# Two mixture-of-experts stages: from eight dense experts to one dense expert and 22 gathered jobs of 256 rows

**Profile.** The page is one execution under the profiler, slowest core; times in us unless marked ns, Lnnn a source line. Parts: engine busy times, 40 slices in busy tenths (PEclk is TensorE's granted clock), DMA queues, the critical chain, the costliest instruction groups (busy, mean ns, idle before and its releaser), DMA issues.

```text
span 1198.2 us, 16397 instructions
## 1 busy us (share of the span) xinstructions
PE 979.4 (82%) x5331; PEld 776.4 (65%) x5331; DVE 847.7 (71%) x2283; ACT 519.2 (43%) x971; POOL 244.2 (20%) x261
## 2 busy tenths in 40 slices
PE   4999999779999989999995578998289447498982
PEld 4788887546666667888874267997144444477972
DVE  6788888768888667887877777462564977784632
ACT  2777777126656646777761023453100101142541
POOL 1000000423322210000002012477200011004773
PEclk9999999879999979999996777999599788769996
DMA  5321221043231103221310022352500000032534
GB/s 151 108 88 53 70 93 48 1 132 107 80 103 58 54 1 108 88 70 60 113 38 1 0 59 50 49 99 63 167 1 0 1 1 0 1 92 38 98 76 130
DMA packets 74125, 76.35 MB, mean 64 GB/s; under 512 B 14788, under 2 KB 57192, under 8 KB 72008
## 3 DMA queue, kind: packets, MB, share of 16 engines
q1 hardware_dynamic: 69512, 65.59, 18.2%
q0 software_dynamic: 4544, 9.89, 5.1%
HBM read 56.85 MB, written 20.71 MB: 65 GB/s over the span
## 4 chain that ended last, share of the span: by engine, by line
PE 67%; DVE 16%; POOL 6%; issue 5%; ACT 3%; DMA 3%; SPq 1%; POOLq 0%; DVEq 0%; ACTq 0%
PE psum_all L802 5%; PE psum_all L804 5%; PE psum_all L803 5%; PE psum_all L789 5%; PE psum_all L791 5%; PE psum_all L790 5%; PE psum_all L1098 4%; PE psum_all L990 3%; PE psum_all L1010 3%; POOL sums L713 3%; PE psum_all L978 3%; DVE small L1355 3%; POOL big L701 2%; PE psum_all L773 2%; PE psum_all L762 2%
## 5 line engine op out<-in xcount | busy, mean ns | idle before, releaser
L1241 ACT ACTIVATE big<-psum_all,b1T 128x512 f32<-128x512 f32 x256 | 179.4, 701 | 85.1 <-PE psum_all L791 85.0
L730 POOL TENSOR_TENSOR rstd<-veps,mhalf 128x8 f32<-128x8 f32 x20 | 34.5, 1723 | 640.7 <-DVE veps L1362 640.7
L1241 ACT ACTIVATE bigr<-psum_all,b1T 128x512 fp32r<-128x512 f32 x192 | 133.7, 697 | 0.0
L1635 DVE CUSTOM_DVE_ANT_0 masked<-psum_all,mask_row 128x512 bf16<-128x512 f32 (+3 forms) x256 | 113.2, 486 | 24.6 <-PE psum_all L990 24.2
L1568 DVE TENSOR_TENSOR bigr<-big,bigr 128x512 fp32r<-128x512 f32 x192 | 120.8, 684 | 0.0
L1264 ACT ACTIVATE big<-psum_all 128x512 f32<-128x512 f32 (+1 forms) x192 | 89.0, 531 | 66.8 <-PE psum_all L978 66.2
L802 PE MATMUL psum_all<-bigr,w2h 128*128 128x512 f32 x256 | 103.4, 404 | 4.8 <-DVE bigr L1571 4.8
L789 PE MATMUL psum_all<-xTh,w1h 128*128 128x512 f32 x256 | 103.2, 403 | 0.0
L790 PE MATMUL psum_all<-xTl,w1h 128*128 128x512 f32 x256 | 102.8, 401 | 0.0
L791 PE MATMUL psum_all<-xTh,w1l 128*128 128x512 f32 x256 | 102.7, 401 | 0.0
L804 PE MATMUL psum_all<-bigr,w2l 128*128 128x512 f32 x256 | 101.2, 395 | 0.0
(11 more groups left out here) (258 smaller groups left out, 2133.2 us busy)
## 6 DMA issues: line engine op xcount, KB each, us to landing
big<-gates SPq DMA_DIRECT2D x16, 1024.0 KB, 4.7
w<-in_L_ffn_W_dram SPq DMA_DIRECT2D x32, 256.0 KB, 3.1
w<-in_L_ffn_moe_w_dram SPq DMA_DIRECT2D x30, 256.0 KB, 4.1
bigr<-qaug SPq DMA_DIRECT2D x16, 256.0 KB, 3.0
sums<-mask_row SPq DMA_DIRECT2D x4, 1024.0 KB, 8.9
big<-sums SPq DMA_DIRECT2D x16, 256.0 KB, 5.0
rows<-xn SPq DMA_DIRECT2D x8, 256.0 KB, 4.3
qaug<-xTh SPq DMA_DIRECT2D x6, 256.0 KB, 3.1
```

Source lines behind the costliest of these rows:

```text
L1241: act_of = lambda dst: A(dst, psum[h][:], ACT.Relu, bias=bias)
L1635: V.tensor_tensor_reduce(masked[:, k % 2, 0:w], psum[k % 3][:, 0:w], mask_row[:, T - w:T], 1.0, -3.0e38, ALU.add, ALU.max, mrow[n_ % 2][:, ...
```

**Timings so far.**

| what | value |
|---|---|
| median of 3 runs | 1199.82 us (1196.97 to 1204.03) |
| the profiled execution: its time | 1200.05 us |
| the profiled execution: its span | 1198.2 us |
| mean granted TensorE clock | 0.897 of full speed |
| PE busy | 979.4 us (82%) |
| DVE busy | 847.7 us (71%) |
| ACT busy | 519.2 us (43%) |
| POOL busy | 244.2 us (20%) |
| PE in the chain that ended last | 67% |
| stage C's experts, 445 to 641 us | PE busy 188.53 us, clock 0.97 |

**Reference program.**

```python
def _L0_ffn_ref(input_emb, W1, b1, W2, b2, Wr, br):   # E = 8 experts, H = 512, TOP_K = 2
    logits = jnp.einsum('bsd,de->bse', input_emb, Wr) + br
    route_w = jax.nn.softmax(logits, axis=-1)
    _, topk_idx = jax.lax.top_k(route_w, TOP_K)
    mask = jax.nn.one_hot(topk_idx, E, dtype=route_w.dtype).sum(-2)
    routed = route_w * mask
    routed = routed / routed.sum(axis=-1, keepdims=True)
    h = jax.nn.relu(jnp.einsum('bsd,edh->ebsh', input_emb, W1) + b1[:, None, None, :])
    expert_out = jnp.einsum('ebsh,ehd->ebsd', h, W2) + b2[:, None, None, :]
    return jnp.einsum('bse,ebsd->bsd', routed, expert_out)

x = x + 0.5 * _L0_ffn_ref(_layernorm(x), ...)     # stage A, rewritten
x = x + _L0_attn_ref(_layernorm(x), ...)          # stage B
x = x + 0.5 * _L0_ffn_ref(_layernorm(x), ...)     # stage C, rewritten
x = x + 0.5 * _L1_ffn_ref(x, ...)                 # stage D: attention, then experts with a capacity of 640 rows
x = x + _L1_attn_ref(_layernorm(x), ...)          # stage E
x = x + 0.5 * _L1_ffn_ref(x, ...)                 # stage F, as D
```

**Modification.** Stages A and C get the scheme of D and F in a new form. Expert 0 runs on all tokens (`all_first`, `all_second`, `all_evict`), with its second layer now in plain fp32 and blocks of 128x128. The tokens of the other seven are laid end to end, each expert's share rounded up to whole jobs of 256 rows; 22 jobs hold any split of the tokens. Which expert a job has is data: ACT loads its number into a register and copies that expert's weights, all of which now stay on chip, into a working buffer, whose address the matmuls know. Each job is two gathers, two transposes, 12 fp32r matmuls of 256 columns, four ReLUs, eight fp32 matmuls, a multiplication by the gate, and two scatters. The loops are unrolled. Besides, in every expert stage ACT now evicts the four turned tiles for the router ahead of their four high halves, where the two alternated.

The core of the diff; what is left out prepares the tables of jobs, loads, and removes the old loops:

```diff
...
+JOB = 256
+JB = JOB // P
+NJ = (2 * B * T + (E - 1) * (JOB - 1)) // JOB
...
+        jw2 = carve(E * FF)
+        jxg = [carve(JB * ROW).rearrange("p (i w) -> p i w", i=JB) for _ in range(3)]
...
+        wall = bigr.rearrange("p (e w) -> p e w", e=E)
+        jw = [v.rearrange("p u f -> p (u f)") for v in (w1h, w1l)]
...
+            yield "weights", (0,)
+            yield "weights", (1,)
+            yield "turn", (0,)
+            yield "bias", (3,)
+            for i in range(TB):
+                yield "all_second", (3, i)
+            yield "low", (0,)
+            yield "all_evict", (3,)
+            for j in range(NJ):
+                yield "first", (j,)
+                if j + 3 < NJ:
+                    yield "place", (j + 3,)
+                if j + 1 < NJ:
+                    yield "turn", (j + 1,)
+                    yield "low", (j + 1,)
+                yield "second", (j,)
+                if j + 4 < NJ:
+                    yield "slots", (j + 4,)
+                yield "evict", (j,)
+                if j + 2 < NJ:
+                    yield "weights", (j + 2,)
...
+                def gather(j):
+                    k = NJ * m + j
+                    pool.wait_ge(s_j["index"], k + 1)
+                    if j >= 3:
+                        pool.wait_ge(s_j["ye"], JEVICTS * m + jevict_no["evict", j - 3] + 1)
+                    for i in range(JB):
+                        pool.indirect_dma_start(jxg[k % 3][:, i], None, rows_d,
+                                                bass.IndirectOffsetOnAxis(job_take[:, j, i:i + 1], 0)).then_inc(s_jxg[k % 3], 16)
+
+                def scatter(j):
+                    k = NJ * m + j
+                    if j == 0:
+                        pool.wait_ge(s_m0, 32 * (no + 1))
+                    if k >= 2:
+                        pool.wait_ge(s_jsum[k % 2], 16 * JB * (k // 2))
+                    pool.wait_ge(s_j["ye"], JEVICTS * m + jevict_no["evict", j] + 1)
+                    for i in range(JB):
+                        pool.indirect_dma_start(sums_d, bass.IndirectOffsetOnAxis(job_put[:, j, i:i + 1], 0),
+                                                jy[k % 2][:, i], None).then_inc(s_jsum[k % 2], 16)
+
+                pool.wait_ge(s_rows, 16 * (B + 2) * (no + 1))
+                for j in range(3):
+                    gather(j)
+                for j in range(NJ):
+                    scatter(j)
+                    if j + 3 < NJ:
+                        gather(j + 3)
...
-                def second(i, m):
-
-                    u, c = m // 4, m % 4
-
-                    pe.wait_ge(s_hl, 8 * i + r * NCHUNK + m + 1)
-
-                    pe.wait_ge(s_c, 8 * i + r * NCHUNK + m + 7)
...
-                        mm(y, w2h[:, u, h], hh[:, v, h], start=(h == 0), stop=False)
-                        mm(y, w2h[:, u, h], hl[:, v, h], start=False, stop=False)
-                        ins = mm(y, w2l[:, u, h], hh[:, v, h], start=False, stop=(h == HB - 1))
...
+                def layer1(step, cols, high, low_, x_high, x_low):
                     for h in range(HB):
-
-                        pe.wait_ge(s_h, 32 * i + r * NCHUNK * HB + 4 * m + h + 1)
-                        hs = slice(P * h, P * h + P)
-                        mm(psum[h][:], w1h[:, u, hs], xTh[:, c], start=True, stop=False)
-                        mm(psum[h][:], w1h[:, u, hs], xTl[:, c], start=False, stop=False)
-                        mm(psum[h][:], w1l[:, u, hs], xTh[:, c], start=False, stop=True).then_inc(s_hps, 1)
-
-                def second(i, m):
-
-                    u, c = m // 4, m % 4
-
-                    pe.wait_ge(s_hl, 8 * i + r * NCHUNK + m + 1)
-
-                    pe.wait_ge(s_c, 8 * i + r * NCHUNK + m + 7)
+                        n = HB * (JFIRSTS * m + jfirst_no[step]) + h
+                        if n >= 3:
+                            pe.wait_ge(s_j["hid"], n - 2)
+                        o, fs = psum[n % 3][:, 0:cols], slice(P * h, P * h + P)
+                        mm(o, high[:, fs], x_high, start=True, stop=False)
+                        mm(o, high[:, fs], x_low, start=False, stop=False)
+                        mm(o, low_[:, fs], x_high, start=False, stop=True).then_inc(s_j["fps"], 1)
...
+                def all_second(d, i):
+
+                    bank = 5 + d % 2
...
+                        ins = mm(psum[bank][:, P * i:P * i + P], jdhid[d % 2][:, h, P * i:P * i + P], jw2[:, P * h:P * h + P],
+                                 start=(h == 0), stop=(h == HB - 1))
...
+                def turn_rows(j):
+
+                    k = NJ * m + j
+                    pe.wait_ge(s_jxg[k % 3], 16 * JB * (k // 3 + 1))
+                    if j:
+                        pe.wait_ge(s_j["raw"], k)
+                    for i in range(JB):
+                        ins = nc.tensor.transpose(psum[3][:, P * i:P * i + P], jxg[k % 3][:, i, 0:C], ident)
+                    ins.then_inc(s_j["turned"], 1)
...
+                def first(j):
+
+                    k = NJ * m + j
+                    pe.wait_ge(s_j["w1"], k + 1)
+                    pe.wait_ge(s_j["split"], k + 1)
+                    layer1(("first", j), JOB, jw[j % 2][:, 0:FF], jw[j % 2][:, FF:2 * FF], js_high, js_low)
+
+                def second(j):
+
+                    k = NJ * m + j
+                    pe.wait_ge(s_j["w2"], k + 1)
+                    pe.wait_ge(s_j["hid"], HB * (JFIRSTS * m + jfirst_no["first", j] + 1))
+                    take(5 + j % 2, s_j["ye"], JEVICTS * m + jevict_no["evict", j] + 1)
+                    for i in range(JB):
+                        for h in range(HB):
+                            ins = mm(psum[5 + j % 2][:, P * i:P * i + P], jhid[:, h, P * i:P * i + P], w2[:, j % 2, h],
+                                     start=(h == 0), stop=(h == HB - 1))
+                    ins.then_inc(s_j["yps"], 1)
...
+                def weights(j):
+                    k = NJ * m + j
+                    if j == 0:
+                        act.wait_ge(s_j["table"], m + 1)
+                        act.wait_ge(s_wlow, E * (no + 1))
+                        act.wait_ge(s_j["w2in"], 16 * (m + 1))
+                        act.wait_ge(s_j["w2rest"], 16 * (E - 1) * (m + 1))
+                    expert[j] = act.value_load(job_expert[0:1, j:j + 1], min_val=1, max_val=E - 1)
+                    if j >= 2:
+                        act.wait_ge(s_j["fps"], HB * (JFIRSTS * m + jfirst_no["first", j - 2] + 1))
                     act.sem_inc(s_tick, 1)
-                    bias = b1T[:, bass.ds(i * (2 * HB) + (u * HB + h), 1)]
-                    act_of = lambda dst: A(dst, psum[h][:], ACT.Relu, bias=bias)
-                    ins = act_of(hid[:, m % 2, h])
-                    if h < HB - 1:
-                        ins = act_of(hh[:, m % 2, h])
-                    ins.then_inc(s_h, 1)
+                    A(jw[j % 2], bigr[:, bass.ds(expert[j] * (2 * FF), 2 * FF)], ACT.Identity).then_inc(s_j["w1"], 1)
+                    if j >= 2:
+                        act.wait_ge(s_j["yps"], JEVICTS * m + jevict_no["evict", j - 2] + 1)
+                    act.sem_inc(s_tick, 1)
+                    A(w2[:, j % 2].rearrange("p h c -> p (h c)"), jw2[:, bass.ds(expert[j] * FF, FF)], ACT.Identity).then_inc(s_j["w2"], 1)
+
+                def first(j):
+                    layer1(("first", j), jhid, JOB, lambda h: b1T[:, bass.ds(expert[j] * HB + h, 1)])
+
+                def turn_rows(j):
+                    act.wait_ge(s_j["turned"], NJ * m + j + 1)
+                    A(js_high, psum[3][:, 0:JOB], ACT.Identity)
+                    A(js_raw, psum[3][:, 0:JOB], ACT.Identity).then_inc(s_j["raw"], 1)
...
+                def slots(j):
+                    k = NJ * m + j
+                    if k >= 2:
+                        dve.wait_ge(s_j["placed"], k - 1)
+                    v, ids = jslot[j % 2], sc["slot_no"][:, 0:JOB]
+                    seq(V.tensor_scalar(v, ids, jstart[:, j:j + 1], None, ALU.is_ge))
+                    V.scalar_tensor_tensor(out=v, in0=ids, scalar=jend[:, j:j + 1], in1=v, op0=ALU.is_lt, op1=ALU.mult).then_inc(s_j["u"], 1)
+
+                def place(j):
+                    k = NJ * m + j
+                    dve.wait_ge(s_j["placed"], k + 1)
+                    blocks = psum[7][:, 0:(P + 1) * JB].rearrange("p (i w) -> p i w", w=P + 1)
+                    seq(V.tensor_copy(tok, blocks[:, :, P]))
+                    tt(junder, blocks[:, :, 0:P], sc["job_slot"][:, JB * j:JB * j + JB].unsqueeze(2).broadcast_to((P, JB, P)),
+                       ALU.is_le).then_inc(s_j["read"], 1)
+                    dve.wait_ge(s_j["read"], k + 1)
+                    seq(V.tensor_reduce(counted, junder, X, ALU.add))
+                    mark(V.scalar_tensor_tensor(out=spare, in0=counted, scalar=float(P), in1=sc["job_spare"][:, JB * (k % 2):JB * (k % 2) + JB],
+                                                op0=ALU.is_equal, op1=ALU.mult))
```

(143 more changed lines are left out.)

360 lines of the change are left out of this document (221 added, 139 removed).

**After the run.** Change in run time: +0.63%.

The change made the kernel slower by 0.6%: 1206.63 us median (1197.89 to 1213.84, 18 runs) against 1198.80 us (1192.65 to 1204.59, 18 runs), ratio 1.0063 with a 95% interval of 1.0039 to 1.0088. The profiled execution took 1213.84 us, with a span of 1212.1 us; it is the slowest of the 18, 7 us above the median, where the profiled execution of the kernel before took 1200.05 us.

A forecast was written before the change was run, and what follows sets the result against it. GpSimd's indirect DMAs were taken to bound the jobs of stages A and C; 41 + 6 + 117 + 18 = 182 us against 196 per stage, 28 us in two, gave 1172 us, range 1143 to 1212 us (8 in 10).

The forecast's parts named there:

- the side that had a chance of 0.22: Whole kernel: slower by over 0.5%, chance 0.22, against 0.66 for faster by over 0.5%.
- the overlap: Jobs of A and C: GpSimd's 5.1 us a job with ScalarE's 4.4 us beside it, taken as 5.3 us.
- the term for the jobs: Stages A and C: 22 jobs at 5.3 us each, 117 us a stage.
- Before the jobs: Stages A and C: 41 us from router to first job, plus 6 us of extra VectorE work.
- Behind the last scatter: End of stages A and C, after the last scatter: 18 us, taken from stage D.
- ScalarE's work: Each job in A and C: ReLUs, evictions and copies take 4.4 us, plus unpriced bias, dynamic addresses and register load.
- The way named for the other side: Stages A and C: register load stalls ScalarE, 6.5 us a job, stage 208 us, kernel about 1224 us; no separate chance.
- The other stages keep their times: Stages other than A and C: times unchanged, except for a microsecond or so from the earlier router.
- microsecond or so from the earlier router: Stages other than A and C: an earlier router changes their times by about a microsecond.

**Why the forecast of a faster kernel was wrong.**

The forecast was 1172 us, 28 us faster; measured were 1206.63 us against 1198.80, 7.8 us slower. That lies inside the stated range of 1143 to 1212 us, but on the side that had a chance of 0.22.

**The main cause: a job of 256 rows took 6.0 us, not 5.3.** The forecast priced a job by its busiest engine, GpSimd with four indirect DMAs, as though three row buffers made the jobs independent. They were not: the second layer of a job stands on TensorE behind the transposes of the next job's rows, and these rows are gathered only after the job two earlier has ended and its scatters have been issued. So a row buffer goes round a ring (free, gathered into, turned, its job ended, free again) of which two jobs share a turn, 12.0 us in the mean. The ring leaves no slack: 14 of the 21 steps of stage A took 4.8 to 5.6 us, near the forecast, but five in which gathered rows landed late took 6.7 to 8.7 us. In these TensorE waited 2.5 to 3.0 us, and the matmuls behind the wait took 2.9 to 3.5 us instead of 1.95, at a lower granted clock (0.52 to 0.62 in four of them). Shown twice, by giving the ring room: with only the order of gathers and scatters on GpSimd swapped TensorE's waits for rows in stage A fell from 24.1 to 12.2 us and the kernel took 1178.6 us, and with a fourth buffer and the old order they fell to 8.4 us and it took 1172.7 us. A job of stage A then took 5.2 and 5.1 us, near GpSimd's own pace (5.16 us for four issues; the last jobs have only two). Why some rows land late stays open; with the fourth buffer they landed even later, 3.5 us after issue in the median against 2.9, and cost less.

The step of the forecast that failed is thus the overlap, and with it the term for the jobs was mis-sized: from the first job's first matmul to the last scatter of stage A the sum had 117 us and the trace has 135.9, of stage C 135. Of the 19 us in stage A some 15 are the longer job; the other 4 are the run-up, since 8.4 us pass from the first job's first matmul to its first scatter, which the sum had counted as one more job of 5.3 us. The two stages together miss the term by 37 us, about 29 of them by the longer jobs, more than the 28 us that were forecast as gain.

**The other terms of the sum held.** Before the jobs: 41 + 6 us forecast, 45.4 us measured (27.59 to 72.97). Behind the last scatter: 18 us forecast, 17.3 measured. ScalarE's work: 4.4 us a job forecast, 4.32 measured, though by two errors that cancel (a ReLU took 0.469 us, not 0.383; the two copies 1.69 us, not 2.10). With the swapped order the jobs took 122.1 us (72.77 to 194.84), 5 us more than the 117 us forecast.

**The way named for the other side was the wrong one.** It said that the register load would stall ScalarE, at 6.5 us a job. The outcome came out on that side, by another mechanism: one load takes 0.278 us in the trace of ScalarE's queue, and with fixed addresses and no load the kernel took 1203.9 us, no different from the change. A ring there was, but through the row buffers and GpSimd. That the outcome fell on that side was no merit of this reason.

**"The other stages keep their times" failed too.** In the profiled pair, in which the changed kernel was 7 us above its median, B is 8.1 us longer, D 4.2, F 1.2, and E 1.8 shorter. In B two things meet. GpSimd clears stage B's buffers while VectorE normalises, and in this execution the sixteen normalisations took 9.62 us where they took 4.86 before; cleared earlier, they took 4.19 and the kernel 1197.7 us, 0.6% less than the change. How much of that gain is the hold-up is not shown: the same two overlapped before the change as well, and in five variants that left the clearing in its place the normalisation took 4.9 us in two profiles and 9.6 in three. The Trainium skill ("SBUF — State Buffer", section "SBUF: two separate sides") calls the port pair that VectorE and GpSimd share "an exclusive lock, not a bandwidth split"; the trace agrees in that VectorE stood still, though here it stood through a run of clears, some 5.6 us, and not through one instruction. Besides, TensorE comes to B from 17 us with nothing to do, where it had been in matrix work until shortly before: its granted clock over the first 35 us of B is 0.60, against 0.71, and 0.60 also with the buffers cleared early, when B was still 2.5 us longer than before. That this is the clock alone was not tried.

**The "microsecond or so from the earlier router" was of the wrong sign.** With the old order of evictions put back the kernel took 1195.5 us, about 0.7% less. In the profiles, one of each kernel, part of it lies in stage F, where the first dense matmul came 14.4 us after the normalisation began in the change and 11.5 us with the old order; the larger part lies in the jobs of A and C, where rows landed sooner, and no step of the forecast or of my theory has that.

**What to carry to other kernels.**

Price a loop of buffered jobs by its rings as well as by its busiest engine: follow one buffer from the moment it is free, through every queue in whose order the refill stands, back to the moment it is free again, and count how many jobs that turn really carries. Work taken ahead on an in-order engine uses up a buffer: three buffers with the next job's transposes in front of this job's second layer carried two jobs a turn. Leave such a ring slack: at 5.5 us a job in the ordinary steps it looked nearly as good as its busiest engine, and five late gathers in stage A made it 6.0. And a wait is worth removing only if its engine's other work may fill it: with the transposes moved back the 24 us of waits per stage were gone and the kernel took 1234.1 us, 27 us more.

**What the runs showed of the hardware.**

Loading a number from on-chip memory into a register of ScalarE took 0.278 us at the median, and leaving out the loads and the addresses made from them changed the kernel's time by nothing that can be measured (ratio 1.0074 without, 1.0063 with them):

```profile
L1441 ACTq TENSOR_LOAD <-job_expert x20: 273/278/375, 76.8 to 191.1; - x20
```

The columns are minimum, median and maximum in ns. TensorE's idling cost twice here: after 3.0 us of waiting the same 16 fp32 instructions took 3.44 instead of 1.95 us, at a granted clock of 0.55 instead of 1.00. Twelve clears on GpSimd, each of 0.51 us and one starting every 0.47 us, held 16 normalisations of VectorE up from 4.2 to 9.6 us in some executions and to 4.9 in others, with the same instructions in the same order. An indirect DMA of 128 rows cost GpSimd one start every 1.3 us, and the rows of a gather were in 2.5 to 4.7 us after its issue, 2.9 at the median, in stage A of the changed kernel.
